# Assembly products one tile ahead, scores two tiles ahead in two banks, in an attention stage on one core

## The edit

There is a second bank for the scores: tile s uses `ps` or `pg` in turn. Scores 0 and 1 come before the loop, and score s+2 at the end of pass s. The assembly product s+1 comes at the start of pass s. The turned tokens 0 to 3 take `ps` and `pg` in turn. On VectorE the assembly addition comes ahead of the next row maximum, and the weight work is dealt out anew: the token scales and tokens of the first four tiles move ahead of row_max(6), the split of the convolution weights behind it. On ScalarE `turned_copy(6)` and `make_ternary(1)` move back.

```diff
@@ -328,7 +328,11 @@
 
         def zn_bank(t):
 
-            return pg if t < GROUP else (pg, pt, ps, pg)[t - GROUP]
+            return (ps, pg)[t % 2] if t < GROUP else (ps, pt, pg, ps)[t - GROUP]
+
+        def score_ps(s):
+
+            return (ps, pg)[s % 2][:, 0:SP]
 
         def down_view(piece):
             return piece.rearrange("p (k c) -> p k c", k=DOWN_K)
@@ -527,7 +531,7 @@
                 act.wait_ge(max_ready, s + 1)
                 if s >= 2:
                     act.wait_ge(prob_turned, s - 1)
-                S.activation(prob[:, s % 2, :], ps[:, 0:SP], ACT.Exp,
+                S.activation(prob[:, s % 2, :], score_ps(s), ACT.Exp,
                              bias=nmax[:, s:s + 1], accum_out=psum_row[:, s:s + 1]).then_inc(prob_ready, 1)
 
             def turned_copy(s):
@@ -672,10 +676,9 @@
             exp(7)
             zn_copy(0)
             x_high(0)
-            turned_copy(6)
-            make_ternary(1)
             zn_copy(1)
             x_high(1)
+            turned_copy(6)
 
             zn_copy(2)
             x_high(2)
@@ -684,6 +687,7 @@
             x_high(3)
 
 
+            make_ternary(1)
             make_ternary(2)
             act.wait_ge(x1_ready, NT)
             silu(0, 0, HALF)
@@ -784,12 +788,13 @@
             def score(s):
                 n, i = divmod(s, 2)
                 pe.wait_ge(e_ready, 2 * n + 2)
-                if s >= 1:
-                    pe.wait_ge(prob_ready, s)
-                T.matmul(ps[:, 0:SP], e12[:, n % 2, 0, i * P:(i + 1) * P], e12[:, n % 2, 1, :],
+                if s >= 2:
+                    pe.wait_ge(prob_ready, s - 1)
+                T.matmul(score_ps(s), e12[:, n % 2, 0, i * P:(i + 1) * P], e12[:, n % 2, 1, :],
                          start=True, stop=True).then_inc(scored, 1)
 
             def assemble(s):
+                pe.wait_ge(xn_cm_ready, s + 1)
                 if s >= 2:
                     pe.wait_ge(w3_added, s - 1)
                 else:
@@ -820,13 +825,16 @@
 
             def turn_zn(t):
                 pe.wait_ge(zn_ready, t + 1)
-                if 1 <= t <= GROUP:
-                    pe.wait_ge(zn_cm_ready, t)
-                    pe.wait_ge(x_lo_ready, t)
+                if t < 2:
+                    pe.wait_ge(prob_ready, NT - 1 + t)
+                elif t <= GROUP:
+                    pe.wait_ge(zn_cm_ready, t - 1)
+                    pe.wait_ge(x_lo_ready, t - 1)
                 elif t == GROUP + 1:
                     pe.wait_ge(prob_t_ready, NT)
                 elif t == GROUP + 2:
-                    pe.wait_ge(prob_ready, NT)
+                    pe.wait_ge(zn_cm_ready, GROUP)
+                    pe.wait_ge(x_lo_ready, GROUP)
                 elif t == GROUP + 3:
                     pe.wait_ge(zn_cm_ready, GROUP + 1)
                 for k in range(KC):
@@ -938,27 +946,32 @@
                 turn_xn(t)
             pe.wait_ge(w_in, 9 * 16)
             reduce(0)
+            assemble(0)
             score(0)
+            score(1)
             for s in range(NT):
                 if s + 1 < NT:
-                    score(s + 1)
-                assemble(s)
+                    assemble(s + 1)
                 if s % 2 == 0 and s + 2 < NT:
                     reduce(s // 2 + 1)
+                if s == 6:
+                    turn_zn(0)
+                    turn_zn(1)
                 if s == 7:
-                    route(0)
-                if s >= 6:
-                    turn_zn(2 * (s - 6))
+                    turn_zn(2)
                 turn_prob(s)
                 if s == 0:
                     for t in REST:
                         turn_xn(t)
                 else:
                     mix(s - 1)
+                if s == 6:
+                    route(0)
                 if s == 7:
+                    turn_zn(3)
                     route(1)
-                if s >= 6:
-                    turn_zn(2 * (s - 6) + 1)
+                if s + 2 < NT:
+                    score(s + 2)
             mix(NT - 1)
             route(2)
             route(3)
@@ -1041,7 +1054,7 @@
 
             def row_max(s):
                 dve.wait_ge(scored, s + 1)
-                V.tensor_reduce(nmax[:, s:s + 1], ps[:, 0:SP], AX.X, ALU.max,
+                V.tensor_reduce(nmax[:, s:s + 1], score_ps(s), AX.X, ALU.max,
                                 negate=True).then_inc(max_ready, 1)
 
             def add_assembly(s):
@@ -1237,55 +1250,55 @@
             dve.wait_ge(w_in, 9 * 16)
             dve.wait_ge(const_ready, 7)
             step(V.tensor_copy(place16[:, :], places[:, :]))
+            add_assembly(0)
             row_max(0)
-
             row_max(1)
-            add_assembly(0)
-
+
+            add_assembly(1)
             row_max(2)
-            add_assembly(1)
             add_attention(0)
 
+            add_assembly(2)
             row_max(3)
-            add_assembly(2)
             add_attention(1)
 
+            add_assembly(3)
             row_max(4)
             lo(0, 0, 0)
-            add_assembly(3)
             add_attention(2)
 
+            add_assembly(4)
             row_max(5)
             lo(0, 0, 1)
+            add_attention(3)
+            token_scales(FIRST)
+            make_tokens(FIRST)
+
+            add_assembly(5)
+            row_max(6)
             dve.wait_ge(conv_hi_ready, 2)
             link(V.tensor_tensor(conv, conv, conv_hi[:, :, :], ALU.subtract))
             link(V.tensor_tensor(bias, bias, bias_hi[:, :], ALU.subtract))
             step(V.tensor_scalar(conv_lo[:, :, :], conv, LOW_SCALE, None, ALU.mult))
             step(V.tensor_scalar(bias_lo[:, :], bias, LOW_SCALE, None, ALU.mult))
-            add_assembly(4)
-            add_attention(3)
+            add_attention(4)
             dve.wait_ge(abs_ready, 3 * ABS_PARTS)
             V.tensor_reduce(abs_sum[:, :], abs_part[:, :, :], AX.X, ALU.add).then_inc(abs_added, 1)
-            token_scales(FIRST)
-
-            row_max(6)
+
+            add_assembly(6)
+            row_max(7)
             dve.wait_ge(abs_summed, 1)
             link(V.tensor_scalar(inv_ws[:, :], abs_all[:, :], 1.0 / (C * W1), QEPS, ALU.mult, ALU.max))
             V.reciprocal(w_scale[:, :], inv_ws[:, :]).then_inc(scale_ready, 1)
-            make_tokens(FIRST)
-            add_assembly(5)
-            add_attention(4)
-
-            row_max(7)
             lo(0, 1, 0)
+            add_attention(5)
+            settle()
             x_low(0)
-            add_assembly(6)
-            add_attention(5)
             x_low(1)
 
-            x_low(2)
             add_assembly(7)
             add_attention(6)
+            x_low(2)
             x_low(3)
 
             add_attention(7)
```

## The program it belongs to

```python
x = x + conv_block(ln_c(x))        # the attention, first stage
t = t + moe(ln_t(t))               # 16 experts, top 4 of 16, and a shared one
x = x + scan(ln_c(x))
t = t + ternary_ffn(ln_t(t))       # weights quantised to -1, 0, 1

def conv_block(x):                 # x: (4, 512, 256)
    e1 = relu(w1 @ x + b1)         # (4, 64, 256)
    e2 = relu(w2 @ x + b2)
    assembly = relu(w3 @ x + b3)   # (4, 512, 256)
    attn = softmax(e1.T @ e2)      # (4, 256, 256)
    return alpha * (x @ attn.T) + assembly
```

## Baseline

| what | value |
|---|---|
| time, median of 3 runs | 994.48 us (990.11 to 999.56) |
| profiled execution, span | 990.2 us |
| granted TensorE clock, mean | 0.979 |
| TensorE busy | 924.9 us (93%) |
| VectorE busy | 636.5 us (64%) |
| ScalarE busy | 543.1 us (55%) |
| first product of the shared expert (L852) starts | 91.30 us |

### Profiler output for the unedited kernel

One profiled execution on the slowest core, in us unless ns is written; L12 is line 12 of the kernel. 1 busy time (PEld: TensorE's weight loads), 2 busy tenths in 40 slices (PEclk: granted clock), 3 DMA queues, 4 the chain that ended last, 5 costly groups with the idle time before them and its releaser, 6 DMA issues. The chain is left out here.

```text
span 990.2 us, 20477 instructions
## 1 busy us (share of the span) xinstructions
PE 924.9 (93%) x7568; PEld 609.5 (62%) x7569; DVE 636.5 (64%) x1299; ACT 543.1 (55%) x857; POOL 149.4 (15%) x174
## 2 busy tenths in 40 slices
PE   5998996999999999999999999999999969984897
PEld 4545543667866766866777767777774438762453
DVE  5388786547755545655556755655674985667776
ACT  3685776456754545654556655655663303233775
POOL 0000101101220220120211120121114731002000
PEclk9999998999999999999999999999999998997999
DMA  8870656777877566686568767866877620000001
GB/s 279 272 259 1 244 168 162 238 222 235 272 249 219 183 216 217 233 247 220 197 214 272 242 232 222 258 227 216 271 231 265 184 82 3 4 3 1 1 22 65
DMA packets 165566, 181.93 MB, mean 184 GB/s; under 512 B 54769, under 2 KB 133105, under 8 KB 165522
## 3 DMA queue, kind: packets, MB, share of 16 engines
q1 hardware_dynamic: 152882, 147.35, 46.7%
q0 software_dynamic: 9936, 32.12, 9.9%
q10 hardware_dynamic: 2704, 1.87, 0.6%
HBM read 155.09 MB, written 14.68 MB: 171 GB/s over the span
## 5 line engine op out<-in xcount | busy, mean ns | idle before, releaser
L1094 DVE SCALAR_TENSOR_TENSOR w_lo<-raw_first,w_hi 128x1024 f16<-128x1024 f32 x144 | 172.7, 1219 | 52.6 <-ACT w_hi L585 52.6
L852 PE MATMUL pa<-x,w_hi 128*128 128x256 f16 (+2 forms) x576 | 171.2, 297 | 3.7 <-DMA x<-early 2.6
L853 PE MATMUL pa<-x,w_hi 128*128 128x256 f16 (+2 forms) x576 | 171.3, 297 | 0.0
L854 PE MATMUL pa<-x,w_lo 128*128 128x256 f16 (+2 forms) x576 | 171.2, 297 | 0.0
L852 PE MATMUL pb<-x,w_hi 128*128 128x256 f16 (+2 forms) x576 | 170.6, 296 | 0.0
L853 PE MATMUL pb<-x,w_hi 128*128 128x256 f16 (+2 forms) x576 | 170.6, 296 | 0.0
L854 PE MATMUL pb<-x,w_lo 128*128 128x256 f16 (+2 forms) x576 | 170.6, 296 | 0.0
L1101 DVE SCALAR_TENSOR_TENSOR between<-pb,between 128x320 f32<-128x320 f32 (+1 forms) x144 | 74.0, 514 | 131.9 <-ACT between L589 131.9
L585 ACT ACTIVATE w_hi<-raw_first 128x1024 f16<-128x1024 f32 x144 | 147.8, 1050 | 14.3 <-PE pt L854 12.9
L1094 DVE SCALAR_TENSOR_TENSOR w_lo<-raw_last,w_hi 128x1024 f16<-128x1024 f32 x72 | 87.7, 1218 | 59.3 <-ACT w_hi L585 59.3
L593 ACT CAST early<-between 128x320 f16<-128x320 f32 (+1 forms) x144 | 68.4, 475 | 95.0 <-DVE between L1101 95.0
(11 more groups left out here) (292 smaller groups left out, 1606.3 us busy)
## 6 DMA issues: line engine op xcount, KB each, us to landing
raw_first<-in_gate_up SPq DMA_DIRECT2D x96, 512.0 KB, 4.9
raw_last<-in_gate_up SPq DMA_DIRECT2D x32, 512.0 KB, 4.0
raw_first<-in_down SPq DMA_DIRECT2D x32, 512.0 KB, 5.4
raw_last<-in_down SPq DMA_DIRECT2D x32, 512.0 KB, 3.6
chunks<-in_f SPq DMA_DIRECT2D x16, 704.0 KB, 5.6
slot_y<-chunks POOLq DMA_DIRECT2D x16, 512.0 KB, 3.3
chunks<-in_f SPq DMA_DIRECT2D x6, 768.0 KB, 4.6
raw_first<-in_sgate SPq DMA_DIRECT2D x6, 512.0 KB, 6.0
```

Of the source, the lines that this page charges most:

```text
L852: T.matmul(out, hi_a, hi_b, start=first, stop=False, **flags)
L853: T.matmul(out, hi_a, lo_b, start=False, stop=False, **flags)
L854: return T.matmul(out, lo_a, hi_b, start=False, stop=last, **flags)
L1094: V.scalar_tensor_tensor(w_lo[:, j % RING, c], raw[j % RING][:, c], W_SCALE, w_hi[:, j % RING, c], ALU.mult, ALU.subtract).then_inc(split_ ...
```

## On the chip

Change in run time: +0.71%.

The changed kernel takes 1000.43 us (median of five runs, 999.5 to 1001.25), beside 994.32 us (989.75 to 999.56) for the kernel before: ratio 1.0071, 95% interval 1.0048 to 1.0094. It is about 6 us slower. The two profiled executions lie 8.6 us apart, 998.8 against 990.2 us of span, and the span of the kernel before is near the low end of its times.

A forecast was written before the change was run, and what follows sets the result against it. TensorE was taken as nearly full, with about 7 us to gain from overlap. Its lead of about 4 us would be lost on VectorE, and a slip of about 4 us passed to the end: 998 us, range 990 to 1005.

The forecast's parts named there:

- The gain of the two banks: On TensorE, two score banks and the early assembly product remove three gaps, so it reaches the sixth tile about 4 us earlier.
- The way to the other side: Strongest contrary case: VectorE catches up, exp(7) comes near 78, the removed gaps stay won, time about 990 us.
- VectorE gives the lead back: On VectorE, the 4.5 us convolution split leaves idle time for behind row_max(6); some 17 us of work put row_max(7) at 81.
- The ternary weights ahead of exp(7): On ScalarE, make_ternary(0), two passes of 1.47 us, still precedes exp(7), which starts near 84 instead of 77.08.
- turn_zn(1) ahead of mix(5): On TensorE, turn_zn(1) must wait for exp(7), whose score's bank it takes, and stands ahead of turn_prob(6) and mix(5).
- some 12 us of products follow: On TensorE behind turn_zn(1): 12 us of products instead of 14, so the first expert product slips from 91.3 to about 96.
- The slip goes on to the end: VectorE's tokens slip by about 4 us, and its dense work up to the slot lists passes that on to the end.
- the alternating banks: Tokens now alternate banks on TensorE, given as the reason for some 12 us of products instead of 14.

## Afterwards

### Why the prediction was right on the time, and where it fell short

The main cause of the slowdown: weight work that had filled idle time on VectorE was moved to places where it delays the last exponential, exp(7), for which TensorE then waited 7.58 us. exp(7) started at 83.88 us instead of 77.08. The row maximum that it needs slipped from 76.64 to 80.27 us, behind the split of the convolution weights. The scale of the ternary weights slipped from 69.22 to 80.79 us, and make_ternary(0), which stands ahead of exp(7) on ScalarE in both kernels, from 70.83 to 81.00. These are rows of the kernel before:

```profile
69.22 0.18 DVE L1274 RECIPROCAL w_scale<-inv_ws 128x3 f32<-128x3 f32 x1
70.83 1.46 ACT L555 ACTIVATE chunks<-chunks,w_scale 128x1408 f32<-128x1408 f32 x1
76.64 0.41 DVE L1044 TENSOR_REDUCE nmax<-ps 128x1 f32<-128x256 f32 x1
79.94 3.60 PE L798 MATMUL pa<-early 128*128 128x512 f32 x8
```

With the split and the scale put back on VectorE, make_ternary(0) put behind exp(7), and the two score banks and TensorE's new order kept (the repaired kernel), exp(7) started at 77.09 and the time was that of the kernel before (ratio 0.9992, 0.9969 to 1.0016), where the changed kernel had 1.0071 (1.0048 to 1.0094).

- **The time.** Forecast 998 us, 990 to 1005, and most likely within 1%. Measured 1000.43 us, 0.7% slower.
- **The gain of the two banks.** The forecast gave it about 4 us of lead on TensorE. Three waits of 1.12, 1.32 and 1.42 us did vanish. The lead was spent at the next scores: one waited 2.05 us for relu(3), which stands on ScalarE behind an absolute sum that waits for a load. That wait, and the 1.7 us that the low clock took from the assembly product behind it (5.40 us instead of 3.70), were not in the forecast's sum. Taking it away in the repaired kernel only brought a wait of 4.61 us for VectorE.
- **The way to the other side.** The forecast said that with exp(7) near 78 the removed gaps would stay won and the time would be about 990 us. Wrong: in the repaired kernel exp(7) came at 77.09, and the time was that of the kernel before. New waits of 5.0 us and 1.7 us of low clock stood where the old waits of 6.6 us had been.
- **VectorE gives the lead back.** Right. The split of the convolution weights, 4.5 us, left a place that then stood idle for 3.39 us before add_attention(3), and came between row_max(6) and row_max(7); the latter was forecast at 81 and measured at 80.27. Put back alone, it brought the ratio to 1.0023 (1.0004 to 1.0041).
- **The ternary weights ahead of exp(7).** Right in the trace: forecast "near 84", measured 83.88; with the ternary work alone put behind it, exp(7) started at 80.78. The runs of that kernel show no gain (ratio 1.0069, 1.0042 to 1.0097), so the ternary work alone is not shown to cost time.
- **turn_zn(1) ahead of mix(5).** Right. Moved behind it, TensorE ran mix(5) at 76.69 instead of 85.87, and the shared expert began 5.5 us earlier; the ratio was 1.0041 (1.0020 to 1.0062).
- **The step that failed: "some 12 us of products follow".** From turn_zn(1) to the first product of the shared expert took 16.1 us (84.57 to 100.67), so that product came at 100.67 and not at about 96. The missing 4 us are the clock. After its 7.58 us wait TensorE had a granted clock of 0.50, the 1.2 GHz level, at 84 to 88 us, and again for a part of 92 to 96 us. Two mixes took 3.49 and 3.58 us in place of 1.88. The Trainium skill, page "TensorE: Matmul & The Clock Gate", section "Part 1: The HAM clock gate", says that "the default state is throttled, and activity releases the throttle"; the trace agrees, with a clock of 0.50 after the long wait, 1.00 at 90 to 92 us, 0.63 and 0.52 at 92 to 96 us after a further wait of 1.66 us, and 1.00 again from 96 us. With products into a free bank filling the wait, the same stretch, from turn_zn(1) on, took 12.2 us (85.47 to 97.64), which is the 12 us of the forecast.
- **The slip goes on to the end.** Forecast 4 us. The slip at the shared expert was 9.4 us, twice the forecast's: 6.8 of exp(7), less 1.4 by which the stretch behind it is shorter (12.86 us with the clock kept, 14.22 before), plus 3.9 of clock. In the traces 10.2 us were left at the slot lists and 8.6 at the end; the medians differ by 6.1. No run shows why the medians differ by less, so it is in part luck that the time came within 3 us of the forecast with a term of 4 us missing.
- **Why the stretch is shorter.** The forecast named the alternating banks. The rows name the order instead. The kernel before waited 2.40 us between the start of exp(7) and turn_zn(1) at 79.48; with the clock kept there were 0.69 us in that place and a new wait of 1.66 us behind it, nearly the same. But assembly product 7, 3.60 us at 79.94 in the kernel before, now runs ahead of exp(7), and turn_prob(6) and mix(5), some 2 us, run behind it.

What stays open: the kernel that kept the clock won 3 us at the shared expert and nothing that its runs can show (ratio 1.0063, 1.0037 to 1.0089). One cause is seen, a load of expert weights whose conversion started only 1.1 us earlier though TensorE came 3.2 us earlier. Whether that explains all of it was not tried. VectorE's order put back with make_ternary(0) left ahead of exp(7) was not run either. In the repaired kernel the scale was ready at 73.6 us and ScalarE was free at 75.2; two passes of 1.47 us from there give an estimate of 78.1 for exp(7), 1 us late. A single trace can also differ from the other runs of its kernel in where the clock falls: the kernel whose relu(3) was freed reached the shared expert at 94.09 us and still had the time of the kernel before.

### What to carry to other kernels

When products are run further ahead on one engine, walk the in-order lists of the engines that feed it: side work that filled an idle place must stay there, and none of it should stand in front of the last result that frees a shared bank. Before counting on the removed waits, find the engine that is busy throughout the stretch, here VectorE, where the 2.05 us wait that was taken from TensorE came back as one of 4.61 us. Count a new wait on TensorE with its aftermath: here 7.58 us of waiting made the next 12 us of work take 16.

### What the runs showed of the hardware that was not expected

The length of a wait alone did not tell whether the clock would fall. In the kernel before, TensorE waited 2.76 us at 79.48 us and stayed at 1.00. In the changed kernel it waited only 2.05 us before score 6, and the product behind it took 5.40 us:

```profile
64.00:66.00 2.00, 1.66 (x4) 0.82 (x5) 1.69 (x13) 1.98 (x5) 0.00 (x0) 0.80 0.90 290
66.00:68.00 2.00, 2.00 (x3) 0.79 (x3) 1.86 (x7) 1.62 (x2) 0.00 (x0) 0.50 0.77 214
68.00:70.00 2.00, 2.00 (x5) 0.85 (x4) 2.00 (x5) 0.00 (x0) 0.00 (x0) 0.85 0.86 305
```

These are stretches of the changed kernel, with the granted clock third from the end. In the kernel that fills the long wait, the same score waited 2.11 us and the product behind it took 3.70:

```profile
65.28 0.70 PE L793 MATMUL ps<-early 64*128 64x256 f32 x2 [2.11 <-ACT early L527]
65.91 3.70 PE L803 MATMUL pa<-early 128*128 128x512 f32 x8
```

Up to there the two programs are the same. So a wait of this length, in the same place, was followed by a loss of 1.7 us in one execution and by none in another.
